# The last segment sum of a graph network: rounds of eight steps, numbers loaded eight at a time, and set-up moved beside the softmax

## The diff under test

`sums1` had a loop over rounds of eight steps in which each step loaded its own number on TensorE, VectorE, ScalarE and GpSimd. Now each of these engines loads eight numbers at the head of a round. TensorE waits for weighed rows at the first and the fifth step of a round, each time for the group of the last of four steps. Its waits for the selection and for the free bank stay with each step. The tiles that don't depend on the softmax are made ahead of it, in a class `Sums`: GpSimd clears the totals, ScalarE issues the weights' transfers and converts the destinations, and SyncE loads the first eight groups' values, all inside the block of the softmax. The softmax's last subtraction, exponential and store are cut in four parts.

```diff
-def softmax_weights(k):
+def softmax_weights(k, t):
...
+        parts = [slice(q * CH // 4, (q + 1) * CH // 4) for q in range(4)]
...
             @block.sync
             def _(sp):
                 sp.dma_start(lg[:, :, :].rearrange("p n h -> p (n h)"), flat(k.logits)).then_inc(s_load, 16)
-                for t, off in ((cur[:, :], 1), (near[:, 0, :], 0), (near[:, 1, :], 2)):
-                    sp.dma_start(t, edge[off:off + EP].rearrange("(p n) -> p n", p=P)).then_inc(s_load, 16)
-                sp.wait_ge(s_exp, 1)
-                sp.dma_start(flat(k.weights_e), lg[:, :, :].rearrange("p n h -> p (n h)")).then_inc(s_out, 16)
-                sp.wait_ge(s_out, 16)
+                for tile, off in ((cur[:, :], 1), (near[:, 0, :], 0), (near[:, 1, :], 2)):
+                    sp.dma_start(tile, edge[off:off + EP].rearrange("(p n) -> p n", p=P)).then_inc(s_load, 16)
+                sp.dma_start(t.dst_i[:, :, :], a["dst_p"].rearrange("p (g l) -> p g l", l=LANES)).then_inc(t.s_dst_i, 16)
+                for g in range(t.U):
+                    t.load_values(sp, g, g)
+                for q, part in enumerate(parts):
+                    sp.wait_ge(s_exp, q + 1)
+                    sp.dma_start(flat(k.weights_e)[:, part.start * HEADS:part.stop * HEADS],
+                                 lg[:, part, :].rearrange("p n h -> p (n h)")).then_inc(s_out, 16)
+                sp.wait_ge(s_out, 16 * len(parts))
+
+            @block.gpsimd
+            def _(pool):
+                pool.memset(t.wt[:, :, :], 0.0).then_inc(t.s_zero, 1)
+                pool.memset(t.agg[:, :, :], 0.0).then_inc(t.s_zero, 1)
 
             @block.tensor
             def _(pe):
@@ -1438,8 +1449,14 @@
 
             @block.scalar
             def _(act):
-                act.wait_ge(s_max, 1)
-                act.activation(lg[:, :, :], lg[:, :, :], ACT.Exp).then_inc(s_exp, 1)
+                act.wait_ge(t.s_zero, 1)
+                t.load_weights(act)
+                act.copy(t.iota_ps, k.iota[:, :]).then_inc(t.s_iota, 1)
+                act.wait_ge(t.s_dst_i, 16)
+                act.copy(t.dst_all[:, 0:GROUPS, :], t.dst_i[:, :, :]).then_inc(t.s_dst_all, 1)
+                for q, part in enumerate(parts):
+                    act.wait_ge(s_max, q + 1)
+                    act.activation(lg[:, part, :], lg[:, part, :], ACT.Exp).then_inc(s_exp, 1)
 
...
-                dve.tensor_tensor(lg[:, :, :], lg[:, :, :], top[:, :, :], ALU.subtract).then_inc(s_max, 1)
-
-
-def sums1(k):
+                for part in parts:
+                    dve.tensor_tensor(lg[:, part, :], lg[:, part, :], top[:, part, :], ALU.subtract).then_inc(s_max, 1)
+
+
+def sums1(k, t, ctx):
...
-            def _(pe):
-                def sums(i, par):
-                    g = pe.value_load(k.step_group[0:1, bass.ds(i + par, 1)], min_val=0, max_val=GROUPS - 1)
-                    t = par % T
-                    pe.wait_ge(s_sel, i + (par + 1))
-                    pe.wait_ge(s_near, g + 1)
-                    pe.wait_ge(s_far, (g + 1) * NF)
-
-                    wait(pe, s_acc, i + (par - T + 1))
-                    for lane in range(LANES):
-                        ins = pe.matmul(agg_ps[t][:, 0:AGG1], sel[:, t, lane, :], rhs[:, bass.ds(g % R, 1), lane, :],
-                                        start=(lane == 0), stop=(lane == LANES - 1))
-                    ins.then_inc(s_agg, 1)
-
-                sweep(pe, STEPS, sums, unroll=U)
...
+    U, R, T, FAR = t.U, t.R, t.T, t.FAR
+    agg, ex, value, dst_all, iota_ps = t.agg, t.ex, t.value, t.dst_all, t.iota_ps
+    sel = k.sb("s1_sel", [P, T, LANES, P], F32, ctx)
+    rhs = k.sb("s1_rhs", [P, R, LANES, AGG1], F32, ctx)
+    s_near, s_far, s_sel, s_agg, s_acc = [k.sem("s1_" + n) for n in ("near", "far", "sel", "agg", "acc")]
+    s_load = t.s_load
+    agg_ps = [k.bank(q) for q in range(T)]
+    NF = HEADS + 1
+
+    H = U // 2
+    by_head = lambda ap: ap.rearrange("p l (h n) -> p l h n", h=HEADS)
+    with nc.Block() as block:
+
+        @block.sync
+        def _(sp):
+            def load(i, par):
+                g = i + par
+
+                k.wait(sp, s_near, g - U + 1)
+                k.wait(sp, s_far, (g - U + 1) * NF)
+                sp.dma_start(t.ex[:, par, :, :].rearrange("p l h -> p (l h)"),
+                             k.weights_e.rearrange("(q l) h -> q (l h)", l=LANES)[bass.ds(g * P, P), :]).then_inc(s_load[par], 16)
+                if not isinstance(g, int) or g >= U:
+                    t.load_values(sp, g, par)
+
+            sweep(sp, GROUPS, load, unroll=U)
+
...
+            with pool.Fori(U, GROUPS - U + 1, U) as i:
+                ends = loaded(pool, k.step_end, i - R, U, 1, STEPS)
+                for par in range(U):
+                    weigh(i, par, ends)
+
+        @block.tensor
+        def _(pe):
+            def sums(i, par, g):
+                b = par % T
+                pe.wait_ge(s_sel, i + (par + 1))
+
+                wait(pe, s_acc, i + (par - T + 1))
+                for lane in range(LANES):
+                    ins = pe.matmul(agg_ps[b][:, 0:AGG1], sel[:, b, lane, :], rhs[:, bass.ds(g % R, 1), lane, :],
+                                    start=(lane == 0), stop=(lane == LANES - 1))
+                ins.then_inc(s_agg, 1)
+
+            def steps(i):
+                groups = loaded(pe, k.step_group, i, U, 0, GROUPS - 1, COUNTED)
+                for par in range(U):
+                    if par % H == 0:
+
+                        last = pe.value_load(k.step_group[0:1, bass.ds(i + (par + H - 1), 1)], min_val=0, max_val=GROUPS - 1)
+                        pe.wait_ge(s_near, last + 1)
+                        pe.wait_ge(s_far, (last + 1) * NF)
+                    sums(i, par, groups[par])
+
+            steps(0)
+            with pe.Fori(U, STEPS - U + 1, U) as i:
+                steps(i)
+
...
+        @block.scalar
+        def _(act):
+            def weigh_far(i, par, ends):
+                if ends:
+
+                    act.wait_ge(s_agg, ends[par])
+                act.wait_ge(s_load[par], landed(i, par, U, 2))
...
-                    pair = dve.value_load(k.step_pair[0:1, bass.ds(i + par, 1)], min_val=0, max_val=GRPS * WINDOWS - 1)
...
+            def steps(i, pair):
+                for par in range(U):
                     if live(i, par, STEPS):
-
+                        select(i, par, pair[par])
...
+                        add(j, q, pair[par])
+
+            steps(0, loaded(dve, k.step_pair, 0, U, 0, GRPS * WINDOWS - 1, COUNTED))
+            with dve.Fori(U, STEPS - U + 1, U) as i:
+                steps(i, loaded(dve, k.step_pair, i, U, 0, GRPS * WINDOWS - 1, COUNTED))
+            pair = loaded(dve, k.step_pair, STEPS, 2, 0, GRPS * WINDOWS - 1, COUNTED)
+            for q in range(2):
+                add(*back(STEPS, q, 2, U), pair[q])
+    output(k, agg, t.wt, t.s_weights, t.n_weights)
 
...
+class Sums:
+
+
+    U, R, T, FAR = 8, 8, 4, 3
+
+    def __init__(self, k, ctx):
+        self.k, self.ctx = k, ctx
+        sb = lambda name, shape, dt=F32: k.sb("s1_" + name, shape, dt, ctx)
+        self.agg = sb("agg", [P, WINDOWS + 1, AGG1])
+        self.wt = sb("wt", [P, 2, D])
+        self.dst_i = sb("dst_i", [P, GROUPS, LANES], I32)
+        self.dst_all = sb("dst_all", [P, GRPS, LANES])
+        self.ex = sb("ex", [P, self.U, LANES, HEADS])
+        self.value = sb("value", [P, self.U, LANES, D])
+        self.s_zero, self.s_weights, self.s_iota = k.sem("s1_zero"), k.sem("s1_weights"), k.sem("s1_iota")
+        self.s_dst_i, self.s_dst_all = k.sem("s1_dst_i"), k.sem("s1_dst_all")
+        self.s_load = [k.sem(f"s1_load{q}") for q in range(self.U)]
+        self.iota_ps = k.bank(7)[:, 0:P]
+        self.n_weights = 17 * 16
+
+    def load_values(self, sp, g, par):
+        rows = self.k.values.rearrange("(q l) d -> q (l d)", l=LANES)[bass.ds(g * P, P), :]
+        sp.dma_start(self.value[:, par, :, :].rearrange("p l d -> p (l d)"), rows).then_inc(self.s_load[par], 16)
+
+    def load_weights(self, eng):
+        a, n = self.k.a, 0
+        for h in range(HEADS):
+            r = 40 * h
+            n += place(eng, self.s_weights, self.wt, r, 0, a["L1_gnn_Wps"][AS * h:AS * (h + 1), :])
+
+            for c in range(3):
+                n += place(eng, self.s_weights, self.wt, r + AS + AV * ((c + 1) % 3), S0 + V0 * c,
+                           a["L1_gnn_Wpv"][AV * h:AV * (h + 1), :])
+        assert n == self.n_weights, n
 
 
 def build(nc, a):
@@ -1724,8 +1780,10 @@
                 layer0_update(k)
         node_phase(k, 1)
         edges1(k)
-        softmax_weights(k)
-        sums1(k)
+        with ExitStack() as sums:
+            t = Sums(k, sums)
+            softmax_weights(k, t)
+            sums1(k, t, sums)
 
 
 def kernel(**inputs):
```

(90 more changed lines are left out.)

## The computation

```python
amax = jax.ops.segment_max(a, dst, num_segments=n)
ex = jnp.exp(a - amax[dst])
den = jax.ops.segment_sum(ex, dst, num_segments=n)
alpha = ex / (den[dst] + 1e-16)
...
agg = jax.ops.segment_sum(alpha * h, dst, num_segments=n)
agg_s = agg[:, :, :AS_].reshape(n, H * AS_)
agg_v = agg[:, :, AS_:].reshape(n, H * AV, 3)
out = node + jnp.concatenate([agg_s @ Wps, jnp.einsum('ncx,cd->ndx', agg_v, Wpv).reshape(n, CV * 3)], axis=-1)
```

## Baseline

| what | value |
|---|---|
| time, median of 3 runs | 4574.16 us (4572.66 to 4580.78) |
| the profiled execution's own time | 4570.3 us |
| span of that execution in the trace | 4568.5 us |
| TensorE matmuls busy | 3969.1 us (87%) |
| VectorE busy | 3699.1 us (81%) |
| ScalarE busy | 3030.3 us (66%) |
| GpSimd busy | 2803.8 us (61%) |
| softmax, from its first load to the issue of its store | 3930.2 to 3990.0 us |
| matmuls of the sums, first start to last end | 4011.3 to 4464.2 us |

### One profiled run, no edit

How to read it: one execution, slowest core, us unless ns; L and a number is a source line. 1 busy time by engine, 2 the same in 40 slices (tenths; PEclk the granted TensorE clock), 3 DMA queues, 4 the chain that set the end, 5 groups by cost and what they waited for, 6 DMA issues and landing times. The chain is left out here.

```text
span 4568.5 us, 119713 instructions
## 1 busy us (share of the span) xinstructions
PE 3969.1 (87%) x25972; PEld 3164.7 (69%) x25973; DVE 3699.1 (81%) x8915; ACT 3030.3 (66%) x10036; POOL 2803.8 (61%) x2878
## 2 busy tenths in 40 slices
PE   1899999999997158999999999999999999377779
PEld 0566666666666038888888888888888888256665
DVE  7488888888884828999999999999999999655553
ACT  0377777777773027888888888888888888344441
POOL 0477777777760037777777777777777777054440
PEclk9899999999998579999999999999999999699995
DMA  1333333232321033333333333333333333165541
GB/s 45 107 72 72 72 71 70 69 70 68 70 58 43 8 95 100 107 108 108 108 108 106 108 109 107 108 106 108 108 108 107 106 109 102 57 181 154 151 129 35
DMA packets 492160, 425.43 MB, mean 93 GB/s; under 512 B 263588, under 2 KB 397903, under 8 KB 491727
## 3 DMA queue, kind: packets, MB, share of 16 engines
q0 software_dynamic: 119808, 204.63, 17.7%
q1 hardware_dynamic: 371342, 219.04, 16.8%
q10 hardware_dynamic: 832, 0.09, 0.0%
HBM read 330.98 MB, written 92.43 MB: 93 GB/s over the span
## 5 line engine op out<-in xcount | busy, mean ns | idle before, releaser
L664 POOL DMA_INDIRECT e_rows<-table,e_src x832 | 855.0, 1028 | 299.9 <-issue 205.2
L1025 POOL DMA_INDIRECT e_msg<-table_src,e_ends x832 | 854.6, 1027 | 282.7 <-issue 262.7
L1035 POOL DMA_INDIRECT e_far<-table_dst,e_ends x832 | 828.1, 995 | 253.5 <-issue 251.3
L1068 PE MATMUL psum<-ident,e_q 128*128 128x128 f32 (+1 forms) x4992 | 706.0, 278 | 118.7 <-ACT e_t L1185 88.4
L1185 ACT COPY e_t<-psum 128x512 f32<-128x512 f32 (+1 forms) x1248 | 688.8, 588 | 151.9 <-PE psum L1068 150.4
L1068 PEld LDWEIGHTS psum<-ident,e_q 128*128 128x128 f32 (+1 forms) x4992 | 553.9, 139 | 284.0 <-ACT e_t L1185 238.3
L711 PE MATMUL psum<-e_msg,e_sel 128*128 128x384 f32 x2048 | 704.5, 486 | 1.5 <-DVE agg L817 1.5
L711 PEld LDWEIGHTS psum<-e_msg,e_sel 128*128 128x128 f32 x2048 | 382.1, 190 | 208.3 <-DVE e_msg L809 2.7
L1548 PE MATMUL psum<-s_rhs,s_sel 128*128 x2048 | 354.0, 317 | 135.0 <-DVE s_sel L1596 47.4
L1548 PEld LDWEIGHTS psum<-s_rhs,s_sel 128*128 128x128 f32 x2048 | 292.7, 191 | 196.2 <-issue 196.2
L701 PE MATMUL psum<-e_fc,e_hid 65*128 65x192 f32 x2048 | 405.3, 341 | 0.0
(11 more groups left out here) (232 smaller groups left out, 9557.9 us busy)
## 6 DMA issues: line engine op xcount, KB each, us to landing
values<-e_outv SPq DMA_DIRECT2D x208, 320.0 KB
s_value<-values SPq DMA_DIRECT2D x208, 320.0 KB, 3.0
e_rows<-table,e_src POOLq DMA_INDIRECT x832
e_rbf<-in_ea_q SPq DMA_DIRECT2D x208, 64.0 KB
e_msg<-table_src,e_ends POOLq DMA_INDIRECT x832
e_far<-table_dst,e_ends POOLq DMA_INDIRECT x832
e_embed<-in_ea_h SPq DMA_DIRECT2D x256, 40.0 KB
e_y<-in_ea_g SPq DMA_DIRECT2D x208, 36.0 KB
```

What stands on the lines that cost most here:

```text
L664: pool.indirect_dma_start(out=rows[:, par, lane, :], out_offset=None, in_=k.table0[:, :], in_offset=bass.IndirectOffsetOnAxis(ap=src[:, pa ...
L1025: pool.indirect_dma_start(out=msg[:, par, lane, :], out_offset=None, in_=k.table_src[:, :], in_offset=bass.IndirectOffsetOnAxis(ap=ends[:, ...
L1035: pool.indirect_dma_start(out=far[:, slot, lane, :], out_offset=None, in_=k.table_dst[:, :], in_offset=bass.IndirectOffsetOnAxis(ap=ends[: ...
L1068: ins = pe.transpose(turn_ps[bank][0:m, lane * P:(lane + 1) * P], src[:, lane, lo:lo + m], k.ident[:, :])
```

## Expected

TensorE's sequencer was taken to bound the sums: 1.13 + 0.25 + 0.10 + 0.10 = 1.58 us a step against 1.77, saving 49 us over 256 steps; with 12 us of set-up, 61 us: 4513 us, range 4482 to 4538.

## On the chip

Change in run time: -3.0%.

The kernel takes 4436.63 us after the change (median of 4 runs, 4430.74 to 4455.59) and 4574.9 us before it (median of 4): a ratio of 0.9703 (95% interval 0.9672 to 0.9733), or 138 us less. That lies 76 us under the predicted 4513 us and 45 us under the lower end of the range, 4482 us.

The account below looks back on a forecast made before the run.

Parts of the forecast that it names:

- The direction and what sets the pace: In the sums, TensorE's own sequencer sets the pace, with 0.59 us of "issue" before each step; faster, chance 0.95.
- the size of the hole that would stay: Before each TensorE step in the sums, 0.25 us of hole stays for two waits and the moving address.
- The first two terms: TensorE's step in the sums: 0.25 us of remaining hole, and 0.10 us for each half round's load and waits.
- the second term: TensorE's load and waits of each half round in the sums, 0.10 us a step.
- The waits for weighed rows: TensorE's waits in the sums, made once per half round; counted with its load at 0.10 us a step.
- The round's loads and branch: At the head of a round of the sums, 0.10 us a step on TensorE.
- VectorE: In the sums, VectorE's selections and additions can follow TensorE at about 1.5 us a step or better.
- The set-up: Ahead of the sums, clearing, weights' transfers and conversion leave the stretch; with a shorter softmax tail, 12 us saved.
- The way to a slower kernel: Early value loads delay the logits' loads and half-round waits hold TensorE: 4590 us; chance of slower 0.02.

## Review

### Why the prediction was wrong

The prediction was 4513 us, 61 us less than before; the kernel took 4436.6 us, 138 us less. "Hole" stands below for a stretch without a weight load in which TensorE waited for nothing that the profile shows. The sequencer is the part of an engine that reads its program; what loads of registers, bounds checks and waits cost it shows in these runs as holes between the engine's instructions.

**The direction and what sets the pace: right.** The prediction held that TensorE's own sequencer sets the pace of the sums, by a hole of 0.59 us before each step. With TensorE's program alone put back into the changed kernel, the hole of 0.59 us came back in every step and the kernel took 4554.3 us; the changed one takes 4436.6 us. This is the main cause of the 138 us: 118 us hang on what TensorE's sequencer has to do in a step.

**The step that failed: the size of the hole that would stay.** The prediction added what remained (0.25 us for two waits and the moving address, 0.10 us a step for the load and waits that stand at the first and fifth step of a round) to the 1.13 us of weight loads and, with 0.10 us for the head of a round, got 1.58 us a step. Measured are 1.27 us: 64 weight loads in 8.96 us without a hole, and 1.16 us once per round. The first two terms were zero, and 0.31 us times 256 steps is 79 us, about the 76 us that were missed. The 0.25 us was an estimate that no run had priced: it puts what the change takes out of a step at 0.34 us of sequencer work. By the runs told below that work was 1.00 us: 0.41 us for the load, 0.31 us for the two waits, and 0.28 us for the bounds check, which the prediction did not name. So in six steps of eight the sequencer fell from 1.72 us to 0.72 us, below the 1.12 us of weight loads (8.96 us over eight steps). From there on adding was wrong too: the sequencer works beside the engine, and a step costs the larger of the two times. The hole isn't smaller but gone, and what is saved beyond it becomes a lead that hides the next costly step; that is why the second term was zero.

**What the sequencer pays, by the runs.** A load with its address costs 0.41 us: with eight single loads at the head of a round in place of one load of eight numbers (4585.5 us), the round's hole was 2.88 us longer, which is 0.41 us for each of seven if the load of eight numbers costs as much as one of a single number. A bounds check costs 0.28 us: without it, a kernel that loads one number in each step went from 4553.8 to 4480.8 us, 73 us less over 256 steps. Two waits on weighed rows with their thresholds cost 0.31 us: the hole was 0.59 us with TensorE's old program and 0.28 us with a load and its check in each step but the waits at the first and fifth step only. Of the 1.72 us, 0.72 us are left for two waits, the moving addresses and the issue of a step.

These prices fit other holes. With a load but no check in each step, 0.72 + 0.41 = 1.13 us is just the weight loads' time, and there was no hole; at the fifth step a second load, its check and two waits add 1.00 us, and the hole there was 1.06 us. With the check too, 1.28 us is due at the fifth step, and 1.31 us was measured. In a kernel that waited for weighed rows in each step, on eight numbers loaded and checked at the head, that head had eight checks more and one load with its check less: 8 x 0.28 - 0.69 = 1.55 us more hole are due, and 1.52 us were measured (2.68 less 1.16). By these prices the fifth step needs, in the changed kernel, 1.72 us, 0.60 us more than the weight loads, and the three steps ahead have gained 0.40 us each; no hole shows. The Trainium skill, "Perfetto Trace Analysis", section "Sequencer Loop", has it that a sequencer pushes engine instructions into a queue and executes control instructions itself. The 64 weight loads of a round in 8.96 us, with no hole at the fifth step, agree.

**The waits for weighed rows: counted, but not needed.** The prediction counted these waits, made once in four steps, beside the load. With the waits back in each step and the numbers still loaded at once, no hole stood within a round: 0.72 + 0.31 = 1.03 us is still under 1.12 us. That kernel's 4521.6 us came from the checks that it had at the head (2.68 us of hole) and from the lower clock behind them. The load with its check, put back into each step, took 4553.8 us, 117 us more than the changed kernel.

**The round's loads and branch: 0.10 us a step predicted, 0.145 us measured** (1.16 us over eight steps). Why the sequencer's lead hides the extra work of the fifth step and so little of the head of a round isn't settled. By the prices above the first step of a round needs at least 0.40 (branch, from holes of 0.99 us between rounds and 0.59 us between steps before the change) + 0.41 + 1.00 + 0.72 = 2.53 us, which is 1.41 us more than its 1.12 us of weight loads, and only 0.25 us of that was hidden. What the branch does to the lead wasn't tried.

**VectorE: right that it can follow.** The prediction had it at 1.5 us a step or better. It follows at 1.27 us, and waits for TensorE once a round. It can do so because its loads were changed too: with VectorE's own load put back in each step the kernel took 4481.6 us, 45 us more.

**The set-up: 12 us predicted, 13.6 us measured** in the two traces, from the last store of logits to the first matmul. Of the 13.6 us, 12.2 us lie between the issue of the last store of weights and the first weight load, and 1.4 us in the softmax.

**The way to a slower kernel did not come.** It had the early value loads delay the softmax's inputs and the half-round waits hold TensorE. VectorE's wait for those inputs was 13.81 us against 13.33 us before, and no hole stood at the fifth step of a round.

### What to carry to other kernels

When an engine shows short holes of "issue" between bursts of work, compare its sequencer's time for a step with the engine's work for it: what counts is the larger of the two, so taking control instructions out pays in full down to the engine's time and, below that, buys a lead that can hide an occasional costly step (0.60 us at the fifth step of a round here, but only 0.25 us at the head of the loop). Count the register loads and their bounds checks first (0.41 and 0.28 us here), fetch the numbers of many steps with one load instruction, not with many at one place, and do so on every engine whose step is near the same length. A wide hole can cost twice, by itself and by the clock behind it.

### What was not expected of the hardware

- Eight numbers in one load instruction on TensorE cost little beside eight single loads: the hole once a round was 1.16 us with the one and 4.04 us with the eight.
- With a hole of 2.68 us at the head of each round, TensorE was granted 1.2 GHz for part of 24 of the 31 rounds behind the first, which took 13.3 us each; with holes of 1.75 and 1.31 us in every 13.95 us the windows show 0.97 to 1.00 of full clock, and with 1.16 us in every 10.1 us 1.00.
- The bounds check of a loaded number, two instructions, was worth 73 us of 4554 us where it stood on the sequencer that set the pace.
